# One block for the stage between a dense and a local attention: casts and first tiles among the last norms, late scalings in halves

## The chip, the cores and the metric

The kernel runs on the 8 cores of one Trainium2 chip. Each core computes one of the 8 sequences of the batch with the same program; nothing passes between cores. The metric is the device time in microseconds of the slowest core. On each core TensorE (PE) multiplies, VectorE (DVE) and ScalarE (ACT) do the elementwise work, and SyncE (SP) and GpSimd (POOL) only issue DMAs here.

## What is computed

The input of a core is x, 2048 tokens by 1024 features. A dense attention layer (16 heads of 64) is followed by two layers of local attention (8 heads of 64, windows of 512 tokens) with a gated feed-forward each. The stage that the change touches is the seam between the first two, in this cut:

```python
x = x + _layernorm(_L0_attn_ref(_layernorm(x), ...))        # "A" norm: over the attention's output
x = x + _layernorm(_L0_ffn_ref(_layernorm(x), ...))         # "H" norm: of the new x, feeds the local layers
# in _L0_ffn_ref, for each of 2 layers:
h = shift_token(x)
qkv = h @ wqkv
q, k = l2norm(q) * qs, l2norm(k) * ksc
q, k = rotary_xpos(q, k)
x = x + local_attention(q, k, v) @ wo
x = x + gated_ffn(layernorm(shift_token(x)))
```

## The kernel before, in words

x stays in SBUF as fp32, features on partitions: 8 chunks of 128 features by 2048 tokens, worked on in four blocks of 512 tokens, q = 0 to 3 (in the local attention: w = 0 to 3). A program is a chain of phases; each phase is one block of five instruction streams, and no engine starts the next phase's stream before all have ended the last one.

The stage between the attentions (`dense_post_phase`, lines 958 to 1182) does, for each q: 64 products of the output projection in 8 groups f, evicted by ScalarE (L1091, `att_ev`), squared by VectorE (L1165), summed over features by 8 products with ones (L1027, "A" sums), Ln and Exp on ScalarE (L1063, L1066: rstd), then on VectorE in two halves of 4 chunks h: scale by rstd (L1129) and add to x (L1132, `x_att`). ScalarE squares the new x (L1080), 8 products sum it (L1038, "H" sums), Ln and Exp give its rstd (the mean is known to be zero), SyncE stores the unscaled x (L986, L988), and VectorE scales x in place by that rstd, 4 chunks per instruction (L1138, L1140, `scale_vector`). What belongs to a block q runs among the projections of the next two; for the last blocks it runs behind them: attention halves of q = 3, H sums of q = 2 and 3, scalings of q = 2 and 3.

The local attention (`inner_attn_phase`, lines 1312 to 1849) begins with a head. VectorE copies the window edges (L1778), casts window 0 of x to bf16 in four parts (L1623, and the edge column L1627), scales two rotation matrices (L1781, L1783, `rrs`), sets the ones of V (L1785), computes a bound for the softmax (L1787 to L1796) and scales window 0 of the rotary tables (L1631, L1633), which SyncE loads at the phase's start (L1391). TensorE multiplies "units" p0, p1, ... of 8 products each: K and Q by 128 features (L1414), V by 128 tokens (L1412); 12 units per window. For each K or Q tile m VectorE casts it from PSUM (L1649, `raw`), squares it (L1654) and multiplies by a table (L1658); TensorE rotates it (L1422, R) and sums its squares (L1431, N); VectorE finishes the rotation (L1664, L1668), ScalarE takes the norm (L1554, L1561) and VectorE scales it (L1680). The head covers p0 to p7 and ends with the first scores (L1491).

Then a loop runs over the steps (w, c, t): w the window, c the pair of heads, t the key step (3 per c for w = 0, else 5). A step has the scores of the next step, Exp on ScalarE (L1603), products with V (L1516), and one unit, one R and one N of tiles that are needed later. The softmax's normalisation of the pair before (L1774, `nrm_vector`) stands on VectorE at t = 1 and releases the V products (L1516) of the next pair. Each engine runs strictly in the order written; the order is that of the code, with tables for what stands in which step.

PSUM banks: projections 0 to 3, A sums 4 and 5, H sums 6 and 7; in the head p0 to p7 take banks 0 to 3, R 6 and 7, N 4 and 5.

Of the kernel before, what the change touches and what calls it, by code (L numbers as in the profile page):

```python
# [957 lines left out]
def dense_post_phase(nc, S, b, oT, wP, attb, psqA, psqH, vTM, pt, tq, sums7, rec7, pb, extra):  # L958
# [14 lines left out]
    def sync(sp):  # L973
# [9 lines left out]
        for q in range(NQB):  # L983
            s0, s1 = S("st_xs%d" % q), S("st_xt%d" % q)
# [45 lines left out]
    def h2_tensor(pe, q):  # L1030
        if q >= 2:
            pe.wait_ge(S("lnvar").h, S("lnvar").at(("H", q - 2)))
        elif q == 0:
            pe.wait_ge(S("bpe").h, S("bpe").at("all"))
            pe.wait_ge(S("o_nrm").h, S("o_nrm").at((7, 3)))
        for c in range(8):
            pe.wait_ge(S("sq").h, S("sq").at(("H", q, c // 4)))
            mm = pe.matmul(pb[:, 6 + q % 2, :], b.c_on[:], psqH[:, c, :], start=(c == 0), stop=(c == 7))  # L1038
        mm.then_inc(S("sumsq").h, S("sumsq").tick(("H", q)))

    def tensor(pe):
# [16 lines left out]
        h2_tensor(pe, 2)  # L1058
        h2_tensor(pe, 3)
# [13 lines left out]
    def h2_ln(sc, q):  # L1073
        ln_scalar(sc, ("H", q), pb[:, 6 + q % 2, :], b.sqm2[:], b.str_[:, q * QB:(q + 1) * QB])
# [68 lines left out]
    def vector(ve):
# [15 lines left out]
        for q in range(NQB):  # L1159
            for f in range(8):  # L1160
# [151 lines left out]
def inner_attn_phase(nc, S, b, ar, l, wkv, wosb, w1b, pb):  # L1312
# [69 lines left out]
    def gpsimd(gp):  # L1382
        gp.dma_start(out=wosb[:], in_=b.wo[l]).then_inc(S("ld_wo").h, S("ld_wo").tick(l, 16))
# [137 lines left out]
    def tensor(pe):  # L1521
# [97 lines left out]
    def cast_vector(ve, w, part):  # L1619
        if w >= 2 and part == 0:  # L1620
# [156 lines left out]
    def vector(ve):  # L1777
        ve.tensor_copy(xbnd[:, :, 0:3], b.x[:, :, 512:1537:512]).then_inc(S("xbnd").h, S("xbnd").tick(("A", l)))  # L1778
        for part in range(4):
            cast_vector(ve, 0, part)  # L1780
# [3 lines left out]
            S("rrs").h, S("rrs").tick(l))  # L1784
        ve.memset(vTMl[:, :, :, 1, :], 1.0).then_inc(S("v_ones").h, S("v_ones").tick(l))  # L1785
# [722 lines left out]
```

## Time and profile before

| | before |
|---|---|
| median of 3 runs (range) | 2244.15 us (2243.25 to 2256.67) |
| profiled execution: time | 2244.45 us |
| its span (slowest core, core 7) | 2242.9 us |
| spans of the 8 cores | 2235.7 to 2242.9 us |
| mean granted TensorE clock | 0.98 |
| busy share PE / DVE / ACT | 93% / 47% / 50% |
| busy PE, 700 to 830 us | 103.14 of 130 us |

The span runs from the first to the last instruction of the core; 1.55 us of the execution's time lie around it. The stage in question lies between 772.8 us (the last projection product) and 819.2 us (the first scores). Times in a timeline are microseconds from the start of the span; a bracket at the end of a row tells how long the engine had been idle and which instruction released it.

### The profile page before, as it was taken

Reading aid. Unit: us, or ns where it says so; the run is one execution under the profiler, and the core shown is the slowest. Engines: PE = TensorE matmul, PEld = TensorE weight load, DVE = VectorE, ACT = ScalarE, POOL = GpSimd, SP = SyncE. Lnnn points to the kernel's source line nnn. Section 1 sums busy time; section 2 is a strip of 40 time slices with the busy share of each in tenths; the row PEclk is TensorE's granted clock in tenths of the full one; section 3 lists DMA queues with packets and bytes.
Section 4 is the critical chain, followed back from the end, with each engine's and each line's share of the span. In section 5 each row is a group of like instructions: output and inputs, shape, how many; then the busy total and the mean of one; then the engine's idle time right before and its main releaser. Section 6 shows DMA issues by size and latency. Waiting matters only on the chain. (4 is left out here: it accounts for less than half of the span.)

```text
span 2242.9 us, 30233 instructions; the slowest of 8 cores (2235.7 to 2242.9 us)
## 1 busy us (share of the span) xinstructions
PE 2084.4 (93%) x9956; PEld 827.2 (37%) x9956; DVE 1045.3 (47%) x1589; ACT 1112.5 (50%) x1248; POOL 108.3 (5%) x183
## 2 busy tenths in 40 slices
PE   5999999999999868998999999998888999999994
PEld 2332223222223323333444444443333444444442
DVE  5323323434355787676225322227678423535436
ACT  3688888999996536655112011105666312123211
POOL 1000000000000000000000011000000000001111
PEclk8999999999999989999999999999999999999997
DMA  9000000110031520002453466340001244547744
GB/s 216 10 10 1 10 11 2 28 48 20 1 132 46 156 91 1 1 1 45 69 101 54 77 113 113 51 88 18 1 1 29 49 77 84 94 77 123 109 77 75
DMA packets 46020, 129.44 MB, mean 58 GB/s; under 512 B 11936, under 2 KB 12192, under 8 KB 44720
## 3 DMA queue, kind: packets, MB, share of 16 engines
q0 software_dynamic: 29248, 90.52, 24.2%
q1 hardware_dynamic: 16624, 36.99, 4.9%
q8 instruction: 88, 1.44, 0.3%
q14 instruction: 60, 0.49, 0.1%
HBM read 193.29 MB, written 17.30 MB: 94 GB/s over the span
## 5 line engine op out<-in xcount | busy, mean ns | idle before, releaser
L855 ACT ACTIVATE arena<-ps,negb 128x1024 bf16<-128x1024 f32 x512 | 553.3, 1116 | 53.4 <-PE ps L745 50.9
L2144 ACT ACTIVATE arena<-ps,s_b1i 128x512 bf16<-128x512 f32 x168 | 115.4, 687 | 440.9 <-PE ps L1962 439.8
L1958 PE MATMUL ps<-arena 128*128 128x512 bf16 x1408 | 332.3, 379 | 1.6 <-DVE arena L2265 1.6
L2265 DVE SCALAR_TENSOR_TENSOR arena<-ps,s_b1i,arena 128x512 bf16<-128x512 f32 (+1 forms) x176 | 132.0, 750 | 405.9 <-ACT arena L2144 400.3
L1962 PE MATMUL ps<-arena 128*128 128x512 bf16 x1344 | 317.5, 379 | 0.0
L1981 PE MATMUL ps<-arena 128*128 128x512 bf16 x1408 | 305.5, 379 | 2.1 <-DVE arena L2265 2.1
L761 PE MATMUL ps<-arena 128*128 128x512 bf16 x1022 | 305.8, 386 | 1.5 <-DVE arena L865 1.0
L745 PE MATMUL ps<-x_res 64*128 64x512 bf16 x1024 | 200.2, 387 | 10.7 <-ACT arena L855 7.0
L1981 PEld LDWEIGHTS ps<-arena 128*128 128x128 bf16 x1408 | 137.5, 98 | 169.0 <-issue 3.8
L1958 PEld LDWEIGHTS ps<-arena 128*128 128x128 bf16 x1408 | 137.4, 98 | 168.7 <-issue 4.4
L1962 PEld LDWEIGHTS ps<-arena 128*128 128x128 bf16 x1344 | 131.5, 98 | 158.6
L1603 ACT ACTIVATE arena<-ps,negl 128x1024 bf16<-128x1024 f32 x144 | 154.1, 1083 | 41.5 <-PE ps L1496 39.8
L797 PE MATMUL ps<-x_res 128*128 128x512 bf16 x448 | 143.7, 381 | 2.0 <-DVE arena L880 2.0
L2273 DVE SCALAR_TENSOR_TENSOR x_res<-ps,s_b,x_res 128x512 f32<-128x512 f32 x64 | 48.1, 751 | 184.4 <-PE ps L1981 184.4
L745 PEld LDWEIGHTS ps<-x_res 64*128 64x128 bf16 x1024 | 50.6, 93 | 219.2 <-issue 219.0
L761 PEld LDWEIGHTS ps<-arena 128*128 128x128 bf16 x1022 | 62.9, 98 | 118.8 <-issue 107.4
L1554 ACT ACTIVATE sqm<-ps,s_cf 128x512 f32<-128x512 f32 x64 | 43.9, 686 | 92.1 <-PE ps L1431 91.8
L1414 PE MATMUL ps<-castbuf,arena 128*128 128x512 bf16 x256 | 64.9, 402 | 15.5 <-DVE arena L1783 14.4
L1516 PE MATMUL ps<-arena 128*128 128x256 bf16 (+3 forms) x444 | 77.1, 308 | 0.6 <-DVE arena L1774 0.6
L865 DVE CAST arena<-ps 128x1024 bf16<-128x1024 f32 x31 | 38.0, 1224 | 82.6 <-PE ps L761 82.6
L1491 PE MATMUL ps<-arena 64*128 64x512 bf16 (+1 forms) x448 | 56.0, 304 | 16.2 <-ACT arena L1603 11.7
L1880 POOL DMA_DIRECT2D arena<-w1t x79 | 41.9, 531 | 566.3 <-PE ps L1962 532.8
(263 smaller groups left out, 2044.2 us busy)
## 6 DMA issues: line engine op xcount, KB each, us to landing
arena<-w1t POOLq DMA_DIRECT2D x84, 512.0 KB, 5.3
arena<-w2t POOLq DMA_DIRECT2D x32, 704.0 KB, 6.8
yT<-x_res SPq DMA_DIRECT2D x8, 1024.0 KB, 4.2
yT<-x_res POOLq DMA_DIRECT2D x28, 256.0 KB, 7.6
arena<-xq SPq DMA_DIRECT2D x3, 2048.0 KB, 16.7
arena<-wkvh POOLq DMA_DIRECT2D x12, 512.0 KB, 7.7
x_res<-xq SPq DMA_DIRECT2D x5, 1024.0 KB, 9.9
x_res<-wqk POOLq DMA_DIRECT2D x8, 512.0 KB, 5.1
```

What stands on the lines that cost most here:

```text
L745: mm = pe.matmul(pb[:, 2 * (gi % 2) + ph, :], kq[r0:r0 + 64, kq_slot(p), 0, kt * 128:kt * 128 + 128], kq[r0:r0 + 64, kq_slot(p), 1, qb * Q ...
L761: mm = pe.matmul(pb[:, 4 + ph, :], vTM[:, p, k, ph:ph + 2, :].rearrange("p a d -> p (a d)"), pt[:, 2 * (gi % 5) + ph, :], start=(k == 0), ...
L797: mm = pe.matmul(pb[:, bank, :], wqk[:, P % 2, j, k, :], hT[:, k, qb * QB:(qb + 1) * QB], start=(k == 0), stop=(k == 7))
L855: sc.activation(pt[:, sl:sl + 2, :], pb[:, 2 * (gi % 2):2 * (gi % 2) + 2, :], AF.Exp, bias=negb[:, gi // 16:gi // 16 + 1], scale=0.125).th ...
L1414: mm = pe.matmul(pb[:, bank, :], wkv[:, 0 if kind == "K" else 1, ci, i * 128:i * 128 + 128], src(w, ci), start=(ci == 0), stop=(ci == 7))
L1516: mm = pe.matmul(pb[:, 4 + ph, q0:q0 + n], vTMl[:, 4 * (kw % 3) + j, c, ph:ph + 2, :].rearrange("p a d -> p (a d)"), pt[:, 2 * (g % 5) + p ...
L1603: sc.activation(pt[:, p0:p0 + 2, c0:QB], pb[:, b0:b0 + 2, c0:QB], AF.Exp, bias=b.negl[:, l:l + 1]).then_inc(S("pl_exp").h, S("pl_exp").tic ...
L1958: mm = pe.matmul(pb[:, sg, :], w1b[jp][:, ci, 0:128], xh[:, sg, ci, :], start=(ci == 0), stop=(ci == 7))
L1962: mm = pe.matmul(pb[:, 2 + sg, :], w1b[jp][:, ci, 128:256], xh[:, sg, ci, :], start=(ci == 0), stop=(ci == 7))
L1981: mm = pe.matmul(pb[:, bank, :], w2r[f][:, j, :] if held else w2b[:, fp, j, :], G[:, j, o:o + QB], start=(j == 0), stop=(j == NJ - 1))
L2144: sc.activation(gel[:, sg, :], pb[:, 2 + sg, :], AF.Gelu, bias=b.s_b1i[:, l, 2 * j + 1:2 * j + 2]).then_inc(S("gelu").h, S("gelu").tick((l ...
L2265: ve.scalar_tensor_tensor(G[0:n, j, o:o + QB], pb[0:n, sg, :], b.s_b1i[0:n, l, 2 * j:2 * j + 1], gel[0:n, sg, :], ALU.add, ALU.mult).then_inc(
```

## The change

The two phases become one block. `dense_post_phase` turns into `dense_post_programs`, which returns its five streams; `inner_attn_phase` takes them as `lead` for layer 0 and runs them ahead of its own. Layer 1 keeps its head, except that its parts are functions now. For layer 0:

- VectorE: after the scalings of q = 1 come the casts of window 0, the ones of V and the softmax bound; then the two attention halves of q = 3; then the edges, the rotation matrices and the head.
- The scalings of q = 2 and 3 are cut in halves (`scale_half`) and stand in the loop, at steps (0,2,0), (0,3,0), (1,1,3) and (1,2,3) (`X_HALF`). Their rstd has a buffer of its own (`late_rstd`, bf16 as before). The edge of window 2 to 3 is copied at (0,3,1).
- TensorE: behind the last A sums stand p0, H sums of q = 2, p1 to p3, then R0, N0, R1, H sums of q = 3, N1, then p4 to p7. N1 waits for the Ln of the H sums of q = 3, whose bank (now 5) it takes.
- SyncE issues the rotary tables ahead of the stores of q = 3, once the last projection is done; GpSimd issues the load of wo directly behind the qkv weights.

```diff
+def h_rstd(qb):
+    return late_rstd[:, qb - 2, :] if qb >= 2 else b.str_[:, qb * QB:(qb + 1) * QB]
+def h_bank(q):
+    return 5 if q == 3 else 6 + q % 2
...
         for q in range(NQB):
+            if q == 3:
+                rot_loads(sp)
...
         att_tensor(pe, 3)
-        h2_tensor(pe, 2)
-        h2_tensor(pe, 3)
...
-        att_vector(ve, 3, 0)
-        att_vector(ve, 3, 1)
-        scale_vector(ve, 2)
-        scale_vector(ve, 3)
...
+X_HALF = {(0, 2, 0): (2, 0), (0, 3, 0): (2, 1), (1, 1, 3): (3, 0), (1, 2, 3): (3, 1)}
...
+    def led_head_tensor(pe):
+        lead.tensor(pe)
+        p_tensor(pe, 0)
+        lead.h2_tensor(pe, 2)
+        for u in range(1, 4):
+            p_tensor(pe, u)
+        pe.wait_ge(S("rrs").h, S("rrs").at(l))
+        r_tensor(pe, 0)
+        n_tensor(pe, 0)
+        r_tensor(pe, 1)
+        lead.h2_tensor(pe, 3)
+        n_tensor(pe, 1)
...
+    def led_head_vector(ve):
+        lead.vector(ve)
+        ve.wait_ge(S("x_new").h, S("x_new").at((1, 1)))
+        for part in range(4):
+            cast_vector(ve, 0, part)
+        ve.wait_ge(S("p_mm").h, S("p_mm").at(31))
+        ones_vector(ve)
+        guard0_vector(ve)
+        lead.att_vector(ve, 3, 0)
+        lead.att_vector(ve, 3, 1)
+        edges_vector(ve, 0, 2)
+        rrs_vector(ve)
...
+            if lead is not None and (w, c, t) in X_HALF:
+                lead.scale_half(ve, *X_HALF[(w, c, t)])
```

On VectorE, before, from the last squares of the projection (L1165) to the first raw tile (L1649):

```order
L1165 TENSOR_TENSOR arena<-arena 128x512 x2
L1129 TENSOR_TENSOR arena<-arena,stat_r 128x2048
L1132 TENSOR_TENSOR x_res<-x_res,arena 128x4x512
L1129 TENSOR_TENSOR arena<-arena,stat_r 128x2048
L1132 TENSOR_TENSOR x_res<-x_res,arena 128x4x512
L1138 TENSOR_TENSOR x_res<-x_res,stat_r 128x4x512
L1140 TENSOR_TENSOR x_res<-x_res,stat_r 128x4x512
L1138 TENSOR_TENSOR x_res<-x_res,stat_r 128x4x512
L1140 TENSOR_TENSOR x_res<-x_res,stat_r 128x4x512
L137 UNCONDITIONAL_BRANCH
```

and in the changed kernel (L1174 are the squares, L1675 the casts, L1840 the ones, L1843 to L1852 the bound, L1137 and L1140 the attention halves, L1701 the first raw tile's cast):

```order
L1174 TENSOR_TENSOR arena<-arena 128x512 x2
L1675 CAST castbuf<-x_res 128x2x512 x4
L1679 CAST castbuf<-x_res 128x4
L1840 MEMSET arena 128x48x64
L1843 TENSOR_TENSOR sqbuf<-s_qkr 128x256
L1846 TENSOR_REDUCE glm<-sqbuf 128x4
L1849 TENSOR_TENSOR glb<-glm 128x2
L1852 TENSOR_SCALAR glb<-glb 128x2
L1137 TENSOR_TENSOR arena<-arena,stat_r 128x2048
L1140 TENSOR_TENSOR x_res<-x_res,arena 128x4x512
L1137 TENSOR_TENSOR arena<-arena,stat_r 128x2048
L1140 TENSOR_TENSOR x_res<-x_res,arena 128x4x512
```

The four scalings and the branch between the phases are gone from here, and casts, ones and bound stand ahead of the attention halves.

On TensorE in the changed kernel, from the last A sums (L1035) to p4 (the second L1434 row holds p4 and p5; L1048 are H sums, L1436 and L1434 units, L1446 an R, L1457 an N):

```order
L1035 MATMUL ps<-arena,c_on 128x512 x8
L1436 MATMUL ps<-castbuf,arena 128x512 x8
L1048 MATMUL ps<-arena,c_on 128x512 x8
L1436 MATMUL ps<-castbuf,arena 128x512 x8
L1434 MATMUL ps<-arena,castbuf 128x512 x16
L1446 MATMUL ps<-stat_m,arena 128x512
L1457 MATMUL ps<-sqbuf,c_bo 128x512
L1446 MATMUL ps<-stat_m,arena 128x512
L1048 MATMUL ps<-arena,c_on 128x512 x8
L1457 MATMUL ps<-sqbuf,c_bo 128x512
L1434 MATMUL ps<-arena,castbuf 128x512 x16
```

Before, both H sums stood directly behind the A sums, as 16 products in one row, and no unit ran ahead of them.

On VectorE in the changed kernel, at steps (0,2,0) to (0,3,1) (L1694 are casts of V, L1732 scales a tile by its norm, L1826 is the softmax's normalisation):

```order
L1694 CAST arena<-ps 128x4x2x64
L1732 TENSOR_TENSOR arena<-stat_r,arena 128x512
L1149 TENSOR_TENSOR x_res<-x_res,arena 128x4x512
L1826 TENSOR_TENSOR arena<-ps,arena 64x512 x2
L1694 CAST arena<-ps 128x4x2x64
L1732 TENSOR_TENSOR arena<-stat_r,arena 128x512
L1694 CAST arena<-ps 128x4x2x64 x2
L1149 TENSOR_TENSOR x_res<-x_res,arena 128x4x512
L1826 TENSOR_TENSOR arena<-ps,arena 64x512 x2
L1701 CAST stat_m<-ps 128x512
```

Each of the two halves (L1149) now stands directly ahead of a normalisation; the rest of the order is as before.

## Rows read from the trace of the kernel before

**Rows 1.** The page: span, and busy time of the engines.

```profile
span 2242.9 us, 30233 instructions; the slowest of 8 cores (2235.7 to 2242.9 us)
PE 2084.4 (93%) x9956; PEld 827.2 (37%) x9956; DVE 1045.3 (47%) x1589; ACT 1112.5 (50%) x1248; POOL 108.3 (5%) x183
```

**Rows 2.** Timeline of VectorE, 776 to 819 us: start, length, operation, idle before.

```profile
776.43 0.75 DVE L1165 TENSOR_TENSOR arena<-arena 128x512 bf16<-128x512 bf16 x2
...
779.62 1.23 DVE L1129 TENSOR_TENSOR arena<-arena,stat_r 128x2048 bf16<-128x2048 bf16 x1 [2.43 <-ACT stat_r L1066]
...
783.58 1.22 DVE L1129 TENSOR_TENSOR arena<-arena,stat_r 128x2048 bf16<-128x2048 bf16 x1
...
787.18 2.29 DVE L1138 TENSOR_TENSOR x_res<-x_res,stat_r 128x2048 f32<-128x2048 f32 x1
...
792.96 2.29 DVE L1138 TENSOR_TENSOR x_res<-x_res,stat_r 128x2048 f32<-128x2048 f32 x1 [1.29 <-ACT stat_r L1066]
...
797.87 2.51 DVE L1623 CAST castbuf<-x_res 128x1024 bf16<-128x1024 f32 x4
...
801.36 2.62 DVE L1785 MEMSET arena<- 128x3072 bf16 x1 [0.58 <-issue]
...
805.26 0.35 DVE L1631 TENSOR_SCALAR arena<-arena,s_qs 128x512 bf16<-128x512 bf16 x1
...
805.90 0.69 DVE L1649 CAST stat_m<-ps 128x512 bf16<-128x512 f32 x1
...
817.22 0.69 DVE L1649 CAST stat_m<-ps 128x512 bf16<-128x512 f32 x1 [1.04 <-PE ps L1414]
...
818.95 0.69 DVE L1649 CAST stat_m<-ps 128x512 bf16<-128x512 f32 x1 [0.17 <-PE ps L1414]
```

**Rows 3.** Timeline of TensorE, 777 to 815 us.

```profile
777.00 1.01 PE L1027 MATMUL ps<-arena,c_on 128*128 128x512 bf16 x2 [2.90 <-DVE arena L1165]
...
789.41 1.86 PE L1038 MATMUL ps<-arena,c_on 128*128 128x512 bf16 x4 [1.73 <-ACT arena L1080]
801.13 6.49 PE L1414 MATMUL ps<-castbuf,arena 128*128 128x512 bf16 x16 [9.85 <-DVE arena L1783]
...
811.77 3.62 PE L1412 MATMUL ps<-arena,castbuf 128*128 128x512 bf16 x16
```

**Rows 4.** Timeline of ScalarE, 787 to 806 us.

```profile
787.35 1.92 ACT L1080 ACTIVATE arena<-x_res 128x2048 bf16<-128x2048 f32 x1 [1.68 <-DVE x_res L1132]
791.38 0.69 ACT L1063 ACTIVATE sqm<-ps,s_cf 128x512 f32<-128x512 f32 x1 [2.11 <-PE ps L1038]
...
805.39 1.28 ACT L1587 ACT_TABLE_LOAD   x1 [12.61 <-DVE glb L1796]
```

**Rows 5.** Busy time by stretch; PEclk is the granted TensorE clock.

```profile
775.00:777.00 2.00, 0.00 (x1) 0.03 (x1) 2.00 (x3) 0.39 (x1) 0.00 (x0) 0.81 0.10 35
...
805.00:807.00 2.00, 2.00 (x6) 0.68 (x5) 1.76 (x6) 1.50 (x3) 0.00 (x0) 0.51 1.04 254
807.00:811.00 4.00, 4.00 (x20) 1.86 (x19) 3.29 (x8) 1.23 (x3) 0.00 (x0) 1.00 0.97 285
```

**Rows 6.** Timeline of window 0 of the loop: VectorE, then TensorE.

```profile
850.01 1.41 DVE L1774 TENSOR_TENSOR arena<-ps,arena 64x512 bf16<-64x512 f32 x2 [0.24 <-ACT arena L1582]
...
858.38 1.40 DVE L1774 TENSOR_TENSOR arena<-ps,arena 64x512 bf16<-64x512 f32 x2
860.67 0.69 DVE L1649 CAST stat_m<-ps 128x512 bf16<-128x512 f32 x1 [0.89 <-PE ps L1414]
...
852.08 1.03 PE L1516 MATMUL ps<-arena 128*128 128x512 bf16 x6
...
860.88 1.03 PE L1516 MATMUL ps<-arena 128*128 128x512 bf16 x6
```

**Rows 7.** Timeline of VectorE in window 1: the two places of `scale_half(3, ...)`.

```profile
896.12 0.69 DVE L1649 CAST stat_m<-ps 128x512 bf16<-128x512 f32 x1 [2.14 <-PE ps L1414]
...
911.64 0.69 DVE L1642 CAST arena<-ps 128x512 bf16<-128x512 f32 x1 [2.45 <-PE ps L1412]
```

More of the change, by code:

```diff
@@ L1382, in gpsimd @@
     def gpsimd(gp):
+        if lead is not None:
+            lead.gpsimd(gp)
         gp.dma_start(out=wosb[:], in_=b.wo[l]).then_inc(S("ld_wo").h, S("ld_wo").tick(l, 16))
@@ L1387, in gpsimd, with rot_loads @@
             gp.dma_start(out=w1b[j], in_=b.w1t[l, j]).then_inc(slot.h, slot.tick(("w1", l, 0, j), 16))
-    def sync(sp):
+    def rot_loads(sp):
+        if lead is not None:
+            sp.wait_ge(S("p_mm").h, S("p_mm").at(31))
         for w in range(NQB):
@@ L1392, in sync @@
                 S("ld_rt%d" % w).h, S("ld_rt%d" % w).tick((l, w), 16))
+    def sync(sp):
+        if lead is not None:
+            lead.sync(sp, rot_loads)
+        else:
+            rot_loads(sp)
     def p_tensor(pe, u):
@@ L1397, in p_tensor @@
         pe.wait_ge(S("cast").h, S("cast").at(("A", l, w)))
+        if lead is not None and u < 4:
+            pe.wait_ge(S("att_ev").h, S("att_ev").at(28 + u))
         if u == 0:
@@ L1421, in r_tensor @@
             bank7_free(pe, ("R", m))
+        elif m == 0 and lead is not None:
+            pe.wait_ge(S("lnvar").h, S("lnvar").at(("H", 2)))
         pe.matmul(pb[:, r_bank(m), :], rrs[:, m % 2, :], raw[:, m % 4, :], start=True, stop=True).then_inc(
@@ L1430, in n_tensor @@
             pe.wait_ge(S("ln").h, S("ln").at((l, 0)))
+        elif m == 1 and lead is not None:
+            pe.wait_ge(S("lnvar").h, S("lnvar").at(("H", 3)))
         pe.matmul(pb[:, n_bank(m), :], b.c_bo[:], b.sq[:, m % 4, :], start=True, stop=True).then_inc(
@@ L1530, in tensor @@
         n_tensor(pe, 1)
+    def led_head_tensor(pe):
[10 more added lines that the diff above has]
+        n_tensor(pe, 1)
+    def tensor(pe):
+        if lead is None:
+            head_tensor(pe)
+        else:
+            led_head_tensor(pe)
         for u in range(4, 8):
@@ L1584, in scalar @@
     def scalar(sc):
+        if lead is not None:
+            lead.scalar(sc)
         if l == 0:
@@ L1619, in cast_vector @@
     def cast_vector(ve, w, part):
+        if lead is not None and part == 0:
+            if w == 1:
+                ve.wait_ge(S("sumsq").h, S("sumsq").at(("H", 3)))
+            elif w >= 2:
+                ve.wait_ge(S("x_new").h, S("x_new").at((w, 1)))
         if w >= 2 and part == 0:
@@ L1775, in nrm_vector, with edges_vector, rrs_vector @@
                              ALU.mult).then_inc(S("ol_nrm").h, S("ol_nrm").tick((l, w, c)))
[L1777 to L1780, printed above, removed]
+    def edges_vector(ve, w0, w1):
+        ve.tensor_copy(xbnd[:, :, w0:w1], b.x[:, :, 512 * w0 + 512:512 * w1 + 1:512]).then_inc(
+            S("xbnd").h, S("xbnd").tick(("A", l, w0)))
+    def rrs_vector(ve):
         ve.tensor_scalar(rrs[:, 0, :], b.c_rr[:], b.s_ks[:, l:l + 1], None, ALU.mult).then_inc(
@@ new lines, in led_head_vector, with head_vector @@
+    def led_head_vector(ve):
[10 more added lines that the diff above has]
+        rrs_vector(ve)
+    def head_vector(ve):
+        edges_vector(ve, 0, 3)
+        for part in range(4):
+            cast_vector(ve, 0, part)
+        rrs_vector(ve)
+        ones_vector(ve)
@@ L1797, in vector @@
+    def vector(ve):
+        if lead is None:
+            head_vector(ve)
+        else:
+            led_head_vector(ve)
         scale_vector(ve, 0)
@@ L1837, in vector @@
                 f_vector(ve, kind, q, p)
+            if lead is not None and (w, c, t) in X_HALF:
+                lead.scale_half(ve, *X_HALF[(w, c, t)])
+            if lead is not None and (w, c, t) == (0, 3, 1):
+                ve.wait_ge(S("x_new").h, S("x_new").at((2, 1)))
+                edges_vector(ve, 2, 3)
             if w < 3 and (c, t) in ((0, 0), (0, 1), (0, 2)):
```

76 lines of the change are left out of this document (42 added, 34 removed).

## The prediction

> **What bounds the kernel now.** I read the page first: TensorE is busy 93% of the span, no other engine over 50% [rows 1]. So time can come only out of places where TensorE stands still, or runs at its lower clock. Then the timelines of the stage, engine by engine. TensorE's shows the hole: behind the last H sums it waits 9.85 us for VectorE's L1783, and its next 16 products take 6.49 us where 16 later ones take 3.62 [rows 3]. That is the granted clock: 0.51 up to 807 us and 1.00 behind it [rows 5], the lower of its two levels (1.2 against 2.4 GHz) after a stretch in which it did little. VectorE's timeline shows who is waited for: it ends the projection's squares at 777.18 (776.43 + 0.75), waits 2.43 us for a norm, does the attention halves of q = 3, then four scalings of 2.29 us with a wait of 1.29 us in them, then casts, ones and bound, and begins the first raw tile at 805.90 [rows 2]. From there to the cast of the last unit of the head, p7, it is paced by TensorE (818.95, released by L1414). So the stage is a chain on VectorE to 805.90, and on TensorE behind it. I sum up to the cast of p7, since the scores follow it as before.
>
> **First part, VectorE to the first raw tile.** Before: 777.18 to 805.90, 28.72 us. In the change the following stands there, each taken from its own rows [rows 2]:
> - casts, edge column and two rotation matrices: 797.87 to 801.36 less the 0.58 idle, 2.91 us (2.51 of it the casts; the small copy of edges I put at nothing);
> - ones and bound: 801.36 to 805.26, 3.90 us;
> - two attention halves at 783.58 to 787.18 each, 3.60, together 7.20 us. Their rstd comes at 779.62, which is hidden now: VectorE is busy with casts and ones until about 783.6;
> - rotary scalings: 805.26 to 805.90, 0.64 us. Their tables are issued once the last projection is done (772.8), 18 us before this, so I put a wait on them at nothing; without this cover it adds what they are late.
>
> Sum 14.65 us, so the first raw tile begins at 791.83, 14.07 us earlier. TensorE is not late for it: p0 needs only the casts (about 779.8) and p0 to p3 with one H sum are 40 products, 16.2 us at the low rate of 6.49 per 16 and 9.1 at the high one. Low throughout, they would end at 796.0, but the clock came back 5.9 us after work resumed at 801.13 [rows 3, 5]; by that they end near 791.4.
>
> **Second part, a new chain.** N1 now waits for the Ln of the H sums of q = 3, and p4 to p7 are queued behind N1 on TensorE; the scores, and so ScalarE's Exp, wait for those. What is late is the second attention half of q = 3: it stands behind casts, ones and bound, and ends 1.04 us ahead of the raw tile (0.64 and 0.40), at 790.8. As before the square starts 0.17 us later (787.18 to 787.35) and takes 1.92 [rows 4]: 792.9. But H sums of q = 3 also stand behind R1, which needs the second raw tile. Raw tiles follow each other by 1.56 us (817.22 to 818.95 less 0.17) [rows 2], so that cast ends at 794.1 and the H sums start at 794.3. Eight products take 3.2 us low, 1.8 high [rows 3]. Between 791.4 and 794.3 TensorE has two products only; it lost its clock inside a 2.9 us wait around 775 to 777 [rows 3, 5], so I take low: 797.6. Ln starts 0.1 later (789.41 + 1.86 to 791.38) and takes 0.69 [rows 4]: 798.4; with N1, p4 starts at 798.9. From p4 (811.77) to the cast of p7 (818.95) it took 7.18 us at the high rate [rows 2, 3]. If the clock again comes back 5.9 us after 794.3, at 800.2, 1.3 us of p4 run low, which adds 0.65. **The cast of p7 falls at 806.7 instead of 818.95: 12.2 us gained.** At high clock from 794.3 on, p4 would start at 797.2 and the cast fall at 804.4, 14.6 us gained; with p4 to p7 low throughout (4 times 1.44 us more than high) at 811.9, 7.1 us gained.
>
> ScalarE has the table load of 1.28 us ahead of L1587 between H norm and first N norm [rows 4]. If it stays, the first norms come 1.3 us later, and still ahead of the cast of p6; I price it at nothing. The page "ScalarE activation tables: per-element evaluation and per-set limits" of the Trainium skill (Table sets in the compiler and the runtime) says that table loads are placed per block; by that joining the blocks drops this one, and the sum stays the same.
>
> **Third part, what is put into the loop.** Four halves of 2.29 us [rows 2]. At (0,2,0) VectorE was free at 849.77, 0.24 us ahead of the normalisation at 850.01; with the half in front that starts at 852.06 and ends 1.41 later at 853.5, while TensorE's V products began at 852.08: 1.4 us late. At (0,3,0) there was no gap ahead of the normalisation at 858.38; now it starts at 858.38 + 1.4 + 2.29 = 862.1, ends at 863.5, and the V products stood at 860.88: 2.6 us late in all, the first delay contained [rows 6]. Behind it VectorE waits for TensorE again (0.89 ahead of 860.67), so it does not grow. In window 1 the halves meet waits for TensorE of 2.14 and 2.45 us [rows 7]: 0.15 and nothing. **Cost 2.7 us.** Bounds: nothing, if gaps elsewhere take them up, and 4 times 2.29 = 9.2 if all lie open.
>
> SyncE's tables now stand ahead of the stores of q = 3, and GpSimd's wo behind the weights; only the halves of window 1 wait for those stores, and they stand about 100 us behind them. Cost nothing.
>
> **Sum.** 12.2 - 2.7 = 9.5 us, from the profiled execution's 2244.45 (span 2242.9 [rows 1] and 1.55 around it; 0.3 above the median of the runs): 2235.0 us. With the clock up from 794.3 it would be 14.6 - 2.7, 2232.5; both are one case with two readings of the clock.
>
> **Rivals.**
> - *The clock stays low through p4 to p7.* For it: the stretch from 791.4 is in short pieces. Against it: from H sums on there is hardly a pause, and it came back after 5.9 us of work before. 7.1 - 2.7 = 4.4 gained, 2240.1 us. The page "TensorE: Matmul & The Clock Gate" (What's actually happening) of the Trainium skill says that throttled is the default state and activity releases it, which speaks for low products behind every pause; rows 5 agree for the pause at 791 to 801 (0.51 still at 805 to 807).
> - *All four halves lie open.* For it: VectorE's chains of raw, R and N feed TensorE all through windows 0 and 1. Against it: the waits in rows 7. 12.2 - 9.2 = 3.0 gained, 2241.5 us. With only both of window 0 open (4.6) it is 2236.9.
> - *The change moves waits only*: the rotary tables or the H chain of q = 3 are some 10 us later than reckoned, and nothing is gained: 2244.5. Against it: the tables have 18 us.
> - *Slower: the low clock lasts into the loop.* Each 16 products cost 2.87 us more low than high [rows 3]. Low over p4 to p7 leaves 4.4 us; 25 more low products use that up, and this is where it decides. Through the 12 units of window 0 (96 products) it would cost 17.2 more: 2257.3. Against it: the loop of before begins at full clock, with little waiting.
>
> **Chances.** The forecast 0.77 (0.5 near 2235.0, 0.27 nearer 2232.5), clock low through p7 0.10, halves open 0.09, waits only 0.02, slower 0.02. The range goes from 2230.0 (14.6 gained and the loop takes nothing: 2229.9) to 2241.5 (halves open), which holds all but the last two and the odd error of a term, 0.85 or so. A measurement of this kernel can tell about 1% from no change, 22 us. No case gains that much, and only the last nears it on the other side: faster 0.01, same 0.98, slower 0.01.
>
> **What would show it.** On the profile of the changed kernel: first raw tile's cast near 791.8, without a wait on a table ahead of it; H sums of q = 3 behind R1 near 794.3; p4 near 798.9 and p7's cast near 806.7; granted clock low in about 793 to 800 and full behind; first V products of (0,2,0) and (0,3,0) waiting for the normalisation L1826, 2.6 us together; the halves of window 1 without a wait of TensorE behind them. The forecast is wrong if p4 starts after 800, or if the distance from p7's cast to the end of the phase grows by more than 5 us.

## The result and the profile after

| | before | changed |
|---|---|---|
| median of 12 runs | 2245.65 us | 2238.36 us |
| ratio to before (95% interval) | | 0.9966 (0.9956 to 0.9976) |
| profiled: slowest core's span | 2242.9 us | 2235.7 us |
| mean of the 8 cores' spans | 2238.7 us | 2231.7 us |

The change gains 7.6 us (5.4 to 9.9), 0.34%: within 1%, and 1.9 us less than the 9.5 forecast. The ratio compares the nine of twelve executions of each kernel in which no die ran longer at a lower clock; the medians are those of all twelve.

The page of the changed kernel, its head, busy times and granted clock; answers to [rows 1]:

```profile
span 2235.7 us, 30235 instructions; the slowest of 8 cores (2229.6 to 2235.7 us)
...
PE 2086.1 (93%) x9956; PEld 827.3 (37%) x9956; DVE 1045.2 (47%) x1590; ACT 1110.8 (50%) x1247; POOL 107.9 (5%) x183
```

The work is the same but for a table load and the copy of edges, which is in two parts now; what differs are the waits and the clock. VectorE on core 7, the core of the rows of before, whose squares end at 771.87 here (771.12 + 0.75); answers to [rows 2]:

```profile
771.12 0.75 DVE L1174 TENSOR_TENSOR arena<-arena 128x512 bf16<-128x512 bf16 x2
771.79 2.49 DVE L1675 CAST castbuf<-x_res 128x1024 bf16<-128x1024 f32 x4
...
774.93 2.62 DVE L1840 MEMSET arena<- 128x3072 bf16 x1 [0.57 <-issue]
...
778.83 1.22 DVE L1137 TENSOR_TENSOR arena<-arena,stat_r 128x2048 bf16<-128x2048 bf16 x1
...
783.83 2.29 DVE L1140 TENSOR_TENSOR x_res<-x_res,arena 128x2048 f32<-128x2048 f32 x1 [0.17 <-DVE arena L1137]
...
787.09 0.69 DVE L1701 CAST stat_m<-ps 128x512 bf16<-128x512 f32 x1
...
799.92 0.69 DVE L1701 CAST stat_m<-ps 128x512 bf16<-128x512 f32 x1 [0.17 <-PE ps L1436]
```

No wait for a norm, and none for the rotary tables, is left ahead of the first raw tile: 15.22 us behind the squares instead of 28.72. The last row is p7's cast, 28.05 behind them instead of 41.77. TensorE there; answers to [rows 3]:

```profile
774.72 3.57 PE L1436 MATMUL ps<-castbuf,arena 128*128 128x512 bf16 x8 [2.33 <-DVE castbuf L1679]
778.08 3.00 PE L1048 MATMUL ps<-arena,c_on 128*128 128x512 bf16 x8
...
788.03 0.38 PE L1446 MATMUL ps<-stat_m,arena 128*128 128x512 bf16 x1 [1.77 <-DVE stat_m L1701]
...
789.69 1.89 PE L1048 MATMUL ps<-arena,c_on 128*128 128x512 bf16 x8
792.51 0.38 PE L1457 MATMUL ps<-sqbuf,c_bo 128*128 128x512 bf16 x1 [0.93 <-ACT sqm L1071]
792.74 3.61 PE L1434 MATMUL ps<-arena,castbuf 128*128 128x512 bf16 x16
...
810.11 0.39 PE L1517 MATMUL ps<-arena 64*128 64x512 bf16 x2 [2.20 <-DVE arena L1732]
...
810.64 1.51 PE L1542 MATMUL ps<-arena 128*128 128x512 bf16 x6
...
812.38 2.92 PE L1436 MATMUL ps<-castbuf,arena 128*128 128x512 bf16 x8
```

N1 (L1457 at 792.51) does wait for the Ln of the H sums, and p4 (792.74) follows it. Only p0 and the H sums behind it run in part at the low clock (3.57 and 3.00 us for 8 products); the rest of the head runs at the high one. But the V products (L1542) take 1.51 us for 6, against 1.03 in [rows 6], and the unit at 812.38 takes 2.92 for 8 products that take 1.89 at the high rate. The clock fell in window 0, just behind the wait of 2.20 us ahead of the scores at 810.11. Busy time by stretch on core 7, the granted clock being the third number from the end, the stretches 18 to 30, 30 to 38, 38 to 46 and 46 to 53 us behind the squares; then the same for core 4 (squares to 777.75); answers to [rows 5]:

```profile
789.87:801.87 12.00, 10.89 (x54) 4.51 (x53) 8.85 (x18) 5.46 (x10) 0.00 (x0) 1.00 0.00 1
801.87:809.87 8.00, 5.05 (x23) 1.92 (x23) 7.02 (x18) 5.11 (x7) 0.00 (x0) 1.00 0.01 2
809.87:817.87 8.00, 7.64 (x35) 3.23 (x36) 3.94 (x8) 2.21 (x3) 0.00 (x0) 0.79 0.00 1
817.87:824.87 7.00, 4.76 (x18) 1.58 (x17) 6.40 (x15) 3.92 (x7) 0.00 (x0) 0.76 0.00 0
```

```profile
795.75:807.75 12.00, 10.85 (x44) 4.32 (x43) 7.50 (x15) 4.14 (x9) 0.00 (x0) 0.86 0.00 1
807.75:815.75 8.00, 6.12 (x33) 2.39 (x32) 7.09 (x17) 4.96 (x7) 0.00 (x0) 1.00 0.00 0
815.75:823.75 8.00, 5.94 (x35) 2.87 (x37) 5.53 (x13) 3.92 (x7) 0.00 (x0) 1.00 0.01 3
823.75:830.75 7.00, 4.48 (x23) 1.55 (x21) 6.42 (x15) 4.50 (x8) 0.00 (x0) 1.00 0.00 0
```

Core 7 kept the clock in the first stretch and lost it in the last two; core 4 did the opposite. So cores with the same instructions differ, and one core's rows are not enough here. The next table takes the same landmarks from every core's VectorE timeline, as us behind the end of the squares, mean of the 8 cores: the first raw tile's cast, p7's cast, the softmax normalisations (L1774, here L1826) of (0,0), of (1,0), and of (3,2), the last in the layer's loop. "Low" is the time at the low level in a stretch, worked out as twice (1 - mean granted clock) times its length; in the kernel before, the stretch from 18 to 30 us lies around the long wait for the casts.

| kernel | first raw | p7 cast | (0,0) | (1,0) | (3,2) | low, 18 to 30 | low, 30 to 53 |
|---|---|---|---|---|---|---|---|
| before | 28.57 | 41.63 | 63.43 | 110.57 | 260.20 | 11.7 | 0.0 |
| changed | 15.22 | 28.99 | 52.01 | 102.38 | 252.56 | 1.8 | 3.4 |
| gain | 13.35 | 12.64 | 11.42 | 8.19 | 7.64 | | |

From the last landmark to the end of the span both take 1205 us (1205.2 and 1204.6). The 12.64 us of the head shrink by 1.2 to the first normalisation, by 3.2 in the rest of window 0, and by 0.6 behind it. That the 7.64 us left equal the gain in time so closely is in part chance: the squares themselves end at 773.3 us on the mean of the cores before and at 774.5 behind the change (773.1 to 775.8 in the other runs), so that the mean span is only 7.0 us shorter.

### The profile page after: what moved, and what is told of

It is laid out like the page before. It is cut to its first block and busy times, and to the rows that moved or that the text cites. A ratio compares the mean times of both kernels' runs of the same rounds, so it can differ in the third digit from the quotient of the medians.

```text
span 2235.7 us, 30235 instructions; the slowest of 8 cores (2229.6 to 2235.7 us)
## 1 busy us (share of the span) xinstructions
PE 2086.1 (93%) x9956; PEld 827.3 (37%) x9956; DVE 1045.2 (47%) x1590; ACT 1110.8 (50%) x1247; POOL 107.9 (5%) x183
## 5 line engine op out<-in xcount | busy, mean ns | idle before, releaser
L2045 PE MATMUL ps<-arena 128*128 128x512 bf16 x1408 | 332.3, 379 | 1.0 <-DVE arena L2352 1.0
L2049 PE MATMUL ps<-arena 128*128 128x512 bf16 x1344 | 317.5, 379 | 0.0
L2068 PE MATMUL ps<-arena 128*128 128x512 bf16 x1408 | 305.5, 379 | 2.1 <-DVE arena L2352 2.1
L761 PE MATMUL ps<-arena 128*128 128x512 bf16 x1022 | 304.0, 384 | 1.5 <-DVE arena L865 1.0
L1542 PE MATMUL ps<-arena 128*128 128x256 bf16 (+3 forms) x444 | 77.0, 308 | 2.6 <-DVE arena L1826 2.6
L1436 PE MATMUL ps<-castbuf,arena 128*128 128x512 bf16 x256 | 65.4, 404 | 7.9 <-DVE arena L1836 4.5
L1436 PE MATMUL ps<-arena 128*128 128x512 bf16 x256 | 66.5, 406 | 3.3 <-DVE arena L1679 2.2
## 6 DMA issues: line engine op xcount, KB each, us to landing
arena<-xq SPq DMA_DIRECT2D x3, 2048.0 KB, 16.2
```

The lines of the kernel that those rows point to most:

```text
L761: mm = pe.matmul(pb[:, 4 + ph, :], vTM[:, p, k, ph:ph + 2, :].rearrange("p a d -> p (a d)"), pt[:, 2 * (gi % 5) + ph, :], start=(k == 0), ...
L1436: mm = pe.matmul(pb[:, bank, :], wkv[:, 0 if kind == "K" else 1, ci, i * 128:i * 128 + 128], src(w, ci), start=(ci == 0), stop=(ci == 7))
L1542: mm = pe.matmul(pb[:, 4 + ph, q0:q0 + n], vTMl[:, 4 * (kw % 3) + j, c, ph:ph + 2, :].rearrange("p a d -> p (a d)"), pt[:, 2 * (g % 5) + p ...
L2045: mm = pe.matmul(pb[:, sg, :], w1b[jp][:, ci, 0:128], xh[:, sg, ci, :], start=(ci == 0), stop=(ci == 7))
L2049: mm = pe.matmul(pb[:, 2 + sg, :], w1b[jp][:, ci, 128:256], xh[:, sg, ci, :], start=(ci == 0), stop=(ci == 7))
L2068: mm = pe.matmul(pb[:, bank, :], w2r[f][:, j, :] if held else w2b[:, fp, j, :], G[:, j, o:o + QB], start=(j == 0), stop=(j == NJ - 1))
```

## The experiments

Ratios are against the kernel before. The landmarks of all runs:

| kernel | ratio (95% interval) | first raw | p7 cast | (0,0) | (1,0) | (3,2) | low, 18 to 30 | low, 30 to 53 |
|---|---|---|---|---|---|---|---|---|
| again | 0.9970 (0.9934 to 1.0006) | 15.22 | 29.78 | 52.81 | 103.21 | 252.84 | 3.9 | 3.4 |
| one_block | 0.9998 (0.9979 to 1.0016) | 27.97 | 40.38 | 63.40 | 110.65 | 260.91 | 9.6 | 1.4 |
| q2_in_head | 0.9977 (0.9966 to 0.9987) | 19.62 | 34.00 | 56.76 | 104.07 | 254.75 | 7.4 | 1.3 |
| casts_late | 0.9979 (0.9970 to 0.9989) | 17.55 | 31.90 | 55.19 | 105.56 | 256.01 | 0.0 | 3.0 |
| halves_behind | 0.9939 (0.9909 to 0.9969) | 15.22 | 29.57 | 52.41 | 99.88 | 250.30 | 3.5 | 3.0 |
| hsum_first | 0.9950 (0.9926 to 0.9975) | 15.22 | 27.96 | 51.00 | 101.38 | 250.97 | 1.0 | 4.9 |
| fill_p9 | 0.9961 (0.9931 to 0.9992) | 15.22 | 29.66 | 53.14 | 103.78 | 253.58 | 3.5 | 1.5 |
| fill_s3 | 0.9968 (0.9954 to 0.9981) | 15.22 | 30.10 | 51.80 | 102.26 | 252.51 | 4.3 | 1.1 |
| fill_head | 0.9947 (0.9933 to 0.9961) | 15.22 | 27.99 | 50.62 | 100.54 | 250.38 | 0.0 | 2.5 |
| both | 0.9947 (0.9934 to 0.9960) | 15.22 | 27.90 | 50.55 | 98.19 | 248.49 | 1.2 | 3.6 |
| both_filled | 0.9930 (0.9915 to 0.9944) | 15.22 | 27.08 | 48.73 | 96.40 | 246.47 | 0.0 | 1.7 |

### again: the changed kernel once more

> The changed kernel itself, once more, as the base of this set. Measured from the end of the projection's last squares on each core's VectorE, the first raw tile's cast stood at 15.2 us, p7's cast at 28.0 to 29.7, and the 15th-and-last softmax normalisation of layer 0 at 249.5 (two cores) or 253 to 255 (six cores); the kernel before had 28.4 to 28.7, 41.5 to 41.8 and 259 to 261. My theory (clock): the six cores lost TensorE's clock once in window 0 (granted 0.6 to 0.7 in a stretch 40 us behind the squares), the two did not, and that is 3.5 to 4 us of the missing gain. It expects again a split of the cores by that stretch's clock, with the same 3.5 to 4 us between them; how many cores fall may differ. The rival (the loop is slower because of its VectorE work) expects all cores alike.

The cores split again, and by the clock: in 30 to 53 us two cores (3, 5) have none at the low level and need 21.8 us from p7's cast to the first normalisation, the other six have 3.4 to 6.6 us low and need 23.4 to 23.5. Before the change it was 21.8 on all eight. A fall there costs 1.6 to 1.7 us; in both profiles of the changed kernel it comes 0.8 to 1.5 us behind the end of TensorE's 2.20 us wait ahead of the scores of (0,1,0). The expected 3.5 to 4 us by (3,2) is not what came: the head differs as well (p7 at 28.0 to 31.6), and later falls in windows 1 to 3 blur the rest. Two cores at 31.6 us had 8.1 us low in the head. The two profiles of the changed kernel also show where the head loses the clock. TensorE's wait for the first raw tile, ahead of R0, is not the same on all cores: it always ends at 16.2 us behind the squares, but the sooner the clock has come back during p0 and the H sums behind it (5.6 to 8.9 us behind the squares), the sooner p0 to p3 are done, and the longer the wait. On the four cores on which it took 1.46 to 1.77 us the clock stayed up; on the twelve on which it took 1.94 to 3.18 us it fell. Core 0 of this run, whose squares end at 772.5:

```profile
788.64 0.58 PE L1446 MATMUL ps<-stat_m,arena 128*128 128x512 bf16 x1 [3.18 <-DVE stat_m L1701]
...
790.38 3.62 PE L1048 MATMUL ps<-arena,c_on 128*128 128x512 bf16 x8
794.93 0.58 PE L1457 MATMUL ps<-sqbuf,c_bo 128*128 128x512 bf16 x1 [0.93 <-ACT sqm L1071]
795.31 5.22 PE L1434 MATMUL ps<-arena,castbuf 128*128 128x512 bf16 x16
800.37 3.62 PE L1436 MATMUL ps<-castbuf,arena 128*128 128x512 bf16 x16
```

That is the course that the prediction drew: H sums and the start of p4 low, then high. Three cores of this run ran like that (the third with 6.8 us low), and none in the first profile of the changed kernel (3.4 us low at most).

### one_block: the boundary alone

```diff
-X_HALF = {(0, 2, 0): (2, 0), (0, 3, 0): (2, 1), (1, 1, 3): (3, 0), (1, 2, 3): (3, 1)}
+X_HALF = {}
...
+        lead.att_vector(ve, 3, 0)
+        lead.att_vector(ve, 3, 1)
+        for q in (2, 3):
+            lead.scale_half(ve, q, 0)
+            lead.scale_half(ve, q, 1)
+        ve.wait_ge(S("x_new").h, S("x_new").at((3, 1)))
+        edges_vector(ve, 0, 2)
+        edges_vector(ve, 2, 3)
```

with casts, rotation matrices, ones and bound behind that, and on TensorE both H sums and then the head of before. SyncE and GpSimd keep the order of the changed kernel, with the rotary tables and wo early.

> The two phases as one block, but with the order of before on VectorE and TensorE: attention halves of q = 3, all four scalings, then edges, casts, rotation matrices, ones and bound, and both H sums ahead of p0. The rotary tables and wo are still issued early. My theory (the gain is the four scalings off the way and the casts in the waits, not the boundary) expects 0.3 to 1.5 us of gain against before: first raw tile 27.2 to 28.2 us behind the squares (before 28.6), p7's cast near 40.8 (before 41.6), the last normalisation of the layer near 259. The rival (the boundary between the blocks itself, with the drain of the engines and the late tables, is worth several us) expects p7's cast at 38 or earlier.

Ratio 0.9998. The first raw tile comes 0.60 us earlier than before, p7's cast 1.25, and at the first normalisation nothing of it is left (63.40 against 63.43). For six of its eight cores lost the clock behind the wait ahead of the scores of (0,1,0), at 1.6 to 1.7 us each, as the changed kernel does, and those of before did not. TensorE on core 0, and its granted clock ahead of and behind 828 us:

```profile
828.21 0.39 PE L1517 MATMUL ps<-arena 64*128 64x512 bf16 x2 [2.17 <-DVE arena L1733]
...
824.00:828.00 4.00, 2.04 (x9) 0.71 (x8) 3.63 (x9) 2.71 (x5) 0.00 (x0) 1.00 0.02 4
828.00:832.00 4.00, 3.79 (x14) 1.59 (x15) 1.17 (x2) 0.00 (x0) 0.00 (x0) 0.59 0.00 0
```

Joining the blocks opens the way to the reordering, and is worth nothing measurable by itself: about 1 us to p7, which the clock took back in this profile. The fall behind this wait does not need the reordering.

### q2_in_head: two of the four scalings back

```diff
         lead.att_vector(ve, 3, 1)
+        lead.scale_half(ve, 2, 0)
+        lead.scale_half(ve, 2, 1)
         edges_vector(ve, 0, 2)
...
+X_HALF = {(1, 1, 3): (3, 0), (1, 2, 3): (3, 1)}
```

> The two scalings of q = 2 stand in the head again, directly behind the attention halves of q = 3; those of q = 3 stay in the loop. The theory expects the first raw tile 4.4 us later (19.6), p7's cast 3 to 4.5 us later than the 28.0 to 31.6 of the changed kernel, and 2.4 us back in window 0 (47.1 us from the first normalisation to that of (0,3)'s successor (1,0), instead of 49.5 and more): 1 to 2 us slower than the changed kernel in all. The rival (in window 0 the halves cost as much as in the head) expects the same time.

First raw tile at 19.62, 4.40 us later, as expected; p7's cast at 34.0, 4.2 to 5.0 later than in the two runs of the changed kernel. From (0,0) to (1,0) it takes 47.3 us, where the changed kernel takes 50.4. Net 0.9 to 1.7 us behind the changed kernel at (1,0) and 1.9 to 2.2 at (3,2). In VectorE's row a half costs its 2.2 us in full; in the loop the two of q = 2 cost less, but not nothing.

### casts_late: the attention halves first

```diff
-        lead.att_vector(ve, 3, 0)
-        lead.att_vector(ve, 3, 1)
         edges_vector(ve, 0, 2)
```

with the two calls ahead of the casts instead, and the H sums of q = 2 ahead of p0.

> The attention halves of q = 3 stand ahead of casts, ones and bound again, and the H sums of q = 2 ahead of p0; the late halves stay in the loop. The theory expects VectorE to wait for the norm again (2.4 and 0.5 us), so the first raw tile at 18.1 instead of 15.2; p0 to p3 now follow the casts, and p7's cast comes 1 to 3 us later than in the changed kernel, about 30 to 32. The rival (N1 behind the Ln of the H sums of q = 3 sets p4, and these sums are now early) expects p7's cast no later than 29.

First raw tile at 17.55 (2.3 us later, 18.1 expected), p7's cast at 31.90: 2.1 to 2.9 later, inside the expectation and against the rival. Early H sums do not help: TensorE now waits 8.6 to 10.1 us for the casts ahead of p0, and R0 starts behind p3 at 20.6 to 21.6 us, without a wait of its own, instead of 16.2. By (3,2) it is 3.2 to 3.5 us behind the changed kernel, though its head never ran low between 18 and 30 us.

### halves_behind: the halves of q = 2 one step later

```diff
-X_HALF = {(0, 2, 0): (2, 0), (0, 3, 0): (2, 1), (1, 1, 3): (3, 0), (1, 2, 3): (3, 1)}
+X_HALF = {(0, 2, 1): (2, 0), (0, 2, 2): (2, 1), (1, 1, 3): (3, 0), (1, 2, 3): (3, 1)}
```

> The two late scalings of q = 2 stand one step later each, at (0,2,1) and (0,2,2), behind the softmax's normalisation instead of ahead of it, in VectorE's waits of 2.2 and 2.1 us for the units. The theory (halves open in window 0 cost 2.4 to 2.6 us because they delay the normalisation) expects that cost back: from the normalisation of (0,0) to that of (0,2) 17.6 us as before the change instead of 20.9 to 22, and 2 to 2.5 us off the time against the changed kernel. The rival (VectorE has too little room in window 0, wherever they stand) expects no gain.

TensorE on core 4 of the changed kernel, a core that kept its clock in window 0: the V products of (0,1,0), (0,2,0) and (0,3,0), with the short rest of each group between them; answers to [rows 6].

```profile
830.56 1.03 PE L1542 MATMUL ps<-arena 128*128 128x512 bf16 x6 [0.28 <-DVE arena L1826]
834.24 0.38 PE L1542 MATMUL ps<-arena 128*128 128x256 bf16 x2
841.65 1.03 PE L1542 MATMUL ps<-arena 128*128 128x512 bf16 x6 [1.20 <-DVE arena L1826]
844.89 0.38 PE L1542 MATMUL ps<-arena 128*128 128x256 bf16 x2
851.70 1.03 PE L1542 MATMUL ps<-arena 128*128 128x512 bf16 x6 [1.09 <-DVE arena L1826]
```

Behind each half TensorE waits for the normalisation, 1.20 and 1.09 us: 2.29 together. With the halves one step later, VectorE of core 0 in halves_behind:

```profile
836.29 1.41 DVE L1826 TENSOR_TENSOR arena<-ps,arena 64x512 bf16<-64x512 f32 x2 [0.24 <-ACT arena L1627]
837.85 0.69 DVE L1694 CAST arena<-ps 128x512 bf16<-128x512 f32 x1 [0.16 <-PE ps L1434]
838.58 0.42 DVE L1732 TENSOR_TENSOR arena<-stat_r,arena 128x512 bf16<-128x512 bf16 x1
838.92 2.29 DVE L1149 TENSOR_TENSOR x_res<-x_res,arena 128x2048 f32<-128x2048 f32 x1
841.22 0.69 DVE L1694 CAST arena<-ps 128x512 bf16<-128x512 f32 x1
841.83 2.29 DVE L1149 TENSOR_TENSOR x_res<-x_res,arena 128x2048 f32<-128x2048 f32 x1
844.05 0.69 DVE L1694 CAST arena<-ps 128x512 bf16<-128x512 f32 x1
844.66 1.40 DVE L1826 TENSOR_TENSOR arena<-ps,arena 64x512 bf16<-64x512 f32 x2
```

Both halves lie where VectorE waited for units before, and the normalisation at 836.29 has its old wait for ScalarE back. From (0,0) to (1,0) it takes 47.0 us on the cores that kept the clock, as before (47.1); in the changed kernel such cores need 49.5 to 49.6. So the place of the halves costs 2.4 to 2.5 us, all of it comes back, and VectorE has the room. On the mean over the cores the step from (0,0) to (1,0) falls from 50.4 to 47.5.

### hsum_first: the H sums of q = 3 ahead of R1

```diff
-        r_tensor(pe, 1)
         lead.h2_tensor(pe, 3)
+        r_tensor(pe, 1)
         n_tensor(pe, 1)
```

> The H sums of q = 3 stand ahead of R1 instead of behind it. The chain theory (p4 to p7 wait for N1, N1 for the Ln of those sums) expects p4 and with it p7's cast 0.9 to 1.3 us earlier after the squares, and that off the time if nothing takes it up. The rival (the head is paced by VectorE's rotations) expects p7's cast where it was, or later by R1's delay of 1 us.

TensorE on core 0:

```profile
792.54 1.89 PE L1048 MATMUL ps<-arena,c_on 128*128 128x512 bf16 x8
794.26 0.38 PE L1446 MATMUL ps<-stat_m,arena 128*128 128x512 bf16 x1
795.35 0.38 PE L1457 MATMUL ps<-sqbuf,c_bo 128*128 128x512 bf16 x1 [0.71 <-ACT sqm L1071]
795.62 3.61 PE L1434 MATMUL ps<-arena,castbuf 128*128 128x512 bf16 x16
```

p7's cast comes at 27.1 us where the clock stayed up, against 28.0 on such cores of the changed kernel: 0.9 us. The mean is 27.96 (28.99 and 29.78). The chain through N1 does set p4. By (3,2) it is 1.6 to 1.9 us ahead; what exceeds the 0.9 goes with less low clock in its head (1.0 us, against 1.8 and 3.9).

### fill_p9, fill_s3, fill_head: discarded products in TensorE's waits

```diff
+# fill_p9: at the start of unit p9 (kind Q), in its own bank
+            pe.matmul(pb[:, bank, :], wkv[:, 0 if kind == "K" else 1, ci, i * 128:i * 128 + 128], src(w, ci),
+                      start=True, stop=True)
...
+# fill_s3: in the bank of the scores of (0,1,0), behind the wait for their Exp, ahead of the wait for their tile
+            pe.matmul(pb[:, b0, :], wkv[:, 0, ci, 0:128], wkv[:, 2, ci, :], start=True, stop=True)
...
+# fill_head: bank 7, ahead of R0's waits
+            pe.matmul(pb[:, 7, :], wkv[:, 0, ci, 0:128], wkv[:, 2, ci, :], start=True, stop=True)
```

Each stands in a loop over ci = 0 to 7: eight products of 512 columns, 1.7 to 1.9 us at the high rate, whose result is overwritten.

> Layer 0 only: eight more products of 512 columns at the start of unit p9, overwritten by its own first, so that TensorE works in most of its 2.2 us wait ahead of the scores of (0,1,0), for 1.7 us of more work. The clock theory expects no stretch with a lower clock about 40 us behind the squares on any core, so that all cores look like the two that kept it: the first normalisation at 51.3 to 51.5, the last of the layer near 250, and 1 to 3 us less time than the changed kernel. The rival (the clock there is not what costs) expects the same time or up to 1.7 us more.

Less low clock in window 0 (1.5 us instead of 3.4), but no gain: from p7's cast to (0,0) it takes 23.5 us, even on core 0, which had no low clock in the stretch. The expectation was wrong in the place: the filling stands ahead of p9 and not in the wait, p9's own cast comes 1.7 us later, and the tile for which TensorE waits is scaled behind it on VectorE. TensorE on core 0, the filling (L1436), p9 (L1442) and the scores (L1523):

```profile
813.08 1.89 PE L1436 MATMUL ps<-castbuf,arena 128*128 128x512 bf16 x8
814.81 1.89 PE L1442 MATMUL ps<-castbuf,arena 128*128 128x512 bf16 x8
...
819.09 0.39 PE L1523 MATMUL ps<-arena 64*128 64x512 bf16 x2 [2.17 <-DVE arena L1738]
```

The wait is 2.17 us long, as without the filling, on all eight cores, and yet none lost the clock behind it; seven lost it at 50 to 53 us instead. So the length of the wait alone does not decide; the work ahead of it, or its moment, counts as well.

> Layer 0 only: eight more products of 512 columns in the bank of the scores of (0,1,0), behind the wait for its Exp and ahead of the wait for its tile, overwritten by the scores. Unlike eight products in p9, where they made p9's own cast 1.7 us later, nothing is queued for their result, and TensorE waited 2.2 us there. The clock theory expects p7's cast to the first normalisation at 21.8 us on every core, as before the change and as on the cores that kept the clock (others had 23.4 to 23.5), and 0.5 to 1.5 us less time than the changed kernel. The rival (cause other than the pause ahead of those scores) expects 23.4 on most cores again.

TensorE on core 0 of fill_s3:

```profile
807.94 0.38 PE L1460 MATMUL ps<-sqbuf,c_bo 128*128 128x512 bf16 x1
808.16 1.89 PE L1514 MATMUL ps<-arena 128*128 128x512 bf16 x8
810.41 0.39 PE L1522 MATMUL ps<-arena 64*128 64x512 bf16 x2 [0.37 <-DVE arena L1737]
```

The wait ahead of these scores shrinks from 2.20 to 0.37 us, and the step from p7's cast to the first normalisation is 21.7 us on all eight cores, 1.3 us less than the changed kernel's mean. That this loss is the clock's, and that it comes from this wait, is thereby shown. In time the gain does not show (0.9968): in this run p7 stood at 30.10, and three cores lost the clock one pair of heads later, which cost them 2.3 us.

> The changed kernel with only the eight discarded products ahead of R0. Its cores had p7's cast at 28.0 us where the clock stayed up from 18 to 30 us behind the squares, and up to 31.6 with 8 us low there. The clock theory expects 28.0 to 28.9 on all cores. The rival (the clock falls in the waits around R0 to N1 all the same, which are too short to fill) expects the same spread of 28.0 to 31.6.

p7's cast at 28.0 us on all eight cores, no low clock between 18 and 30 us, (3,2) at 250.38 (252.56 and 252.84), ratio 0.9947. The filling leaves 0.2 to 1.5 us of the wait ahead of R0. Here it pays: (3,2) comes 2.2 to 2.5 us earlier, although the intervals of the ratios (0.9933 to 0.9961 here, 0.9956 to 0.9976 for the changed kernel) overlap slightly. The wait for the first raw tile was the pause around which the head lost its clock.

### both and both_filled

`both` joins hsum_first and halves_behind; `both_filled` adds the fillings of fill_s3 and fill_head.

> The H sums of q = 3 ahead of R1 and the two late halves of q = 2 behind the normalisations, together. They act in different places (head, window 0), so the theory expects the two gains to add: p7's cast at 27 to 28.5 us behind the squares, 47.0 to 47.6 us from the first normalisation to that of (1,0), the last normalisation of the layer near 248.5, and 11 to 12.5 us less time than before the change. The rival (what one gains, the next wait takes) expects no more than either alone, 8 to 10 us.

> As the one before, with eight discarded products of 512 columns ahead of R0 (bank 7, in TensorE's wait of 1.8 us for the first raw tile) and eight ahead of the scores of (0,1,0). The clock theory expects fewer low stretches in the head and window 0: under 1 us low on average behind the first raw tile up to 53 us (the changed kernel 3.4 and more), so up to 2 us less time than without the fillings. The rival (the low stretches move to the next pause) expects the same time.

(3,2) at 248.49: 4.1 to 4.4 us ahead of the changed kernel, where the two apart gave 1.6 to 1.9 and 2.3 to 2.5. They add in the trace; by the ratios, 0.9947 against 0.9950 and 0.9939, the time can't tell the sum from either part. With the fillings (3,2) stands at 246.47, p7's cast at 27.0 to 27.1 and the first normalisation at 48.7 to 48.8 on every core. The average low time in window 0 is 1.7 us, more than the 1 us expected, since on four cores the clock now falls one step later, and the gain is 2.0 us as far as the trace tells. `both_filled` is the fastest kernel of the study: 0.9930 (0.9915 to 0.9944), 15.7 us less than before the change.

## Why the prediction was right and where it was off

- **First part, VectorE to the first raw tile: right, 0.57 us short.** Forecast 14.65, measured 15.22 on all cores. The term that was mis-sized is "casts, edge column and two rotation matrices: 797.87 to 801.36 less the 0.58 idle": the 0.57 us of issue ahead of the ones [rows 2] were taken off, and they are still there. Norm wait and tables were hidden as said. What q2_in_head and casts_late lose against the changed kernel confirms the two sources: scalings off the path, casts and ones in the norm's wait.
- **Second part, the chain over N1: right.** p7's cast was forecast 12.2 us earlier, with 14.6 and 7.1 as the ends; measured 12.64 on the mean of the cores and 13.7 on core 7. hsum_first showed that the H sums behind R1 set p4. The clock in this part was taken as low from 794.3 to 800.2. It is that on three cores of `again`; in the first profile two cores had none of it, near the forecast's other reading of 14.6, and six had 1.3 to 3.4 us. So it is partly luck that their mean lies at the central number.
- **Third part, the halves in the loop: right by cause, by size and by place.** Forecast 1.4 + 1.2 (2.6) for window 0; on cores with a steady clock 2.4 to 2.5, and TensorE's two waits are 1.20 and 1.09. halves_behind brings all of it back. In window 1 the cast behind the first half follows it without idle time, and no cost shows on such cores: from (1,0) to (3,2) they need 148.4 to 148.8 us, where the kernel before needs 148.8 to 150.1.
- **The step that failed** is the clock behind the head: "granted clock low in about 793 to 800 and full behind", and, in the rival on the low clock in the loop, "the loop of before begins at full clock, with little waiting". On six of eight cores TensorE lost the clock right behind its wait of 2.2 us ahead of the scores of (0,1,0); that is 1.6 to 1.7 us each, 1.2 on the mean. The same wait stood in the kernel before, some 21 us ahead of [rows 6], and left the clock up on all eight cores in its profile:

```profile
829.26 0.39 PE L1491 MATMUL ps<-arena 64*128 64x512 bf16 x2 [2.17 <-DVE arena L1680]
...
829.70 1.03 PE L1516 MATMUL ps<-arena 128*128 128x512 bf16 x6
```

  The prediction gave no term to this wait and read from that profile that the clock holds through the loop. More falls follow: the rest of window 0 costs 3.2 us, of which the halves explain 2.4, and another 0.6 goes behind it. Against the forecast the head gave 0.4 more, and the stretch to the first normalisation, the rest of window 0 and what follows took 1.2, 0.5 and 0.6 more: a net 1.9. It is no rival's case in full: the clock came back each time.
- **Table load.** ScalarE had none between H norm and first N norm any more, and no time went with it: before, it had stood in 12.61 us of idle time [rows 4]. By the rule of the page "ScalarE activation tables: per-element evaluation and per-set limits" of the Trainium skill (Table sets in the compiler and the runtime), loads are placed per block; the trace agrees, with 1.28 us at L1587 in [rows 4] and no such row in the changed kernel.
- **Open:** why the clock falls behind this wait on some cores and not on others, and on none in the profile of before. It is not the reordering alone, since one_block lost it on six cores with the order of before. Filling the wait prevents the fall there (fill_s3), and so did more work ahead of it with the wait unchanged (fill_p9). In the changed kernel the fall goes with the core's own history: the two cores that kept the clock are those whose low stretch in the head began last, at 17.8 and 18.0 us, where the others had theirs at 15.9 to 17.3 us or none. No run tests that. One profile of the kernel before can't tell either whether it always keeps its clock.

## What to carry to other kernels

Work that only has to be done some time is worth moving off a chain that ends a stage, but look at the instruction directly behind its new place: the same two scalings cost 2.4 us ahead of a normalisation and nothing one step later, in a wait of the same engine. Joining two blocks pays through the order that it allows, not by itself. Where TensorE's waits of about 2 us follow each other, price them at both clocks and read all cores. Put discarded products into the wait itself, where they end before it does, and not ahead of a unit whose result the wait hangs on.

## What was unexpected of the hardware

- With the same instructions, cores of one run spent 0 to 8.1 us at the low clock level between 18 and 30 us behind the squares, and p7's cast came at 28.0 to 31.6 us accordingly (run `again`). In the kernel before, the eight cores lay within 0.4 us.
- That spread begins with the moment at which the clock came back at the start of the head: it was 5.6 to 8.9 us behind the squares, an earlier return left TensorE a longer wait for the first raw tile (3.18 against 1.46 us), and around the longer waits the clock fell again. p7's cast came at 28.0 us on the four cores on which the clock had come back last, and at 28.8 to 31.6 us on the five on which it had come back first.
- Waits of 1.9 to 3.2 us in the head and of 2.2 us ahead of the scores of (0,1,0) were followed by a fall of the granted clock on most cores, but not on all: hsum_first kept it behind waits of 1.94 to 1.99 us in the head on three cores. The page "TensorE: Matmul & The Clock Gate" of the Trainium skill (What's actually happening) has the engine throttled by default and released by activity; the trace agrees, in that with eight extra products of no use in the first of these waits no core of fill_head had a low clock between 18 and 30 us, and (3,2) came at 250.38 us instead of 252.56 and 252.84.
